# Score products of four row strips in one call, and a new order of every attention step

## What was changed

TensorE issues the scores of all four strips in one call, in the order of the two halves c and the four strips g. In layer 2 the causal mask goes into the banks first, and the scores are added to it. The call waits for all four copies of the step before. All engines' lists are put in a new order: ScalarE does the four exponent groups of a tile in a row; the tokens of the tile after next are turned at a step's end; the residual is added one step earlier. GpSimd does the second norm in layer 1, in two instructions, and in layer 0 the copy of the turned tokens, for all but the last four tiles. The keys' release is counted per half.

```diff
+            def normalise2(b, p):                                  # GpSimd
+                t = NB + b
+                pool.wait_ge(s_rs2, t + 1)
+                wait(pool, s_xl, t)
+                stand(12)
+                pool.tensor_tensor(XL[:, b, :], X[:, b, :], mv2[p][:, 0:1].broadcast_to([P, D]), ALU.subtract).then_inc(s_cen, 1)
+                pool.wait_ge(s_cen, b + 1)
+                stand(13)
+                pool.tensor_tensor(XL[:, b, :], XL[:, b, :], rstd2[p][:, :].broadcast_to([P, D]), ALU.mult).then_inc(s_xl, 1)
...
+            def keep_turned(b, p):                                 # GpSimd
+                pool.wait_ge(s_fTe, b + 1)
+                pool.tensor_copy(xT_all[:, :, bass.ds(b * P, P)], xfT[p][:, :, :]).then_inc(s_xall, 1)
...
-                    if before:                                     # ScalarE, step
-                        exponents(t - 1, 3, q)
-                    if following is not None:
-                        tokens_out(following, t + 1, q)
-                    if for_ffn:
-                        ffn_tokens_out(phase, b - 4, p)
                     exponents(t, 0, p)
-                    if following is not None:
-                        keys_out(following, t + 1, q)
...
                     exponents(t, 1, p)
-                    if before:
-                        reciprocals_out(t - 1, q)
+                    if for_ffn:
+                        ffn_tokens_out(phase, b - 4, p)
                     exponents(t, 2, p)
+                    exponents(t, 3, p)
                     if following is not None:
+                        keys_out(following, t + 1, q, t if before else 0)
                         queries_out(following, t + 1, q)
+                        reciprocals_out(t, p)
+                    if second is not None:
+                        tokens_out(second, t + 2, p)
...
+                    if before is not None:                         # VectorE, step
+                        reciprocals(t - 1, q)
+                        repeat_reciprocals(t - 1, q)
+                        probs_out(t - 1, 3)
+                    maxima(t, 0)
+                    route(2 if places else 1)
+                    maxima(t, 1)
+                    if before is not None:
+                        heads_out(t - 1, q)
+                    maxima(t, 2)
+                    route(1 if places else 2)
...
+                    maxima(t, 3)
...
+                    if second is not None:
+                        stats_of(x, bx, p)
...
+                    probs_out(t, 0)
...
+                    if before is not None:
+                        residual(stream[before], t - 1, at(b, -1))
...
+                    probs_out(t, 1)
...
                     if second is not None:
                         normalise(x, t + 2, bx, p)
                     if before3 is not None:
                         normalise2(before3, at(b, -3), q)
...
                     if following is not None:
                         values_out(following, t + 1, q)
+                    probs_out(t, 2)
+                    if layer != 1 and neighbour(layer, b, -4) == layer:
+                        logits_out(phase, b - 4, p)
...
-            def scores(layer, t, half, p):                         # TensorE
-                groups = range(2 * half, 2 * half + 2)
-                if half == 0:
-                    pe.wait_ge(s_Kbd, DC * t + DC)
-                    pe.wait_ge(s_Qe, t + 1)
-
-                wait(pe, s_PT, NG * (t - 1) + 2 * half + 2)
+            def scores(layer, t, p):
+                if layer == 2:
+                    for g in range(NG):
+                        wait(pe, s_PT, NG * (t - 1) + g + 1)
+                        pe.matmul(ps_S[g][:, :].rearrange("p (h k) -> p h k", h=HG), ident_b[:, :],
+                                  causal[:, :].unsqueeze(1).broadcast_to([P, HG, P]), start=True, stop=False,
+                                  skip_group_check=True)
+                pe.wait_ge(s_Qe, t + 1)
+                wait(pe, s_PT, NG * t)
                 for c in range(DC):
-                    for g in groups:
+                    pe.wait_ge(s_Kbd, DC * t + c + 1)
+                    for g in range(NG):
                         rows = slice(RG * g, RG * g + RG)
...
+                    if before is not None:                         # TensorE, step
+                        spread_reciprocals(t - 1, q, t + 1, NB * phase + b - 4 if read else 0)
+                    scores(layer, t, p)
+                    if before is not None:
+                        weigh_values(t - 1, 1, q)
                     if following is not None:
                         keys(following, t + 1, q, t - 1 if before is not None else t0)
+                    if for_ffn:
+                        turn_ffn(phase, b - 4, p, t, t + 1)
+                    if following is not None:
+                        queries(following, t + 1, q)
+                    turn_probs(t, 0)
+                    if before is not None:
+                        output(before, t - 1, q)
...
                     turn_probs(t, 1)
+                    if following is not None:
+                        values(following, t + 1, q, t if before is not None else t0, NB * phase + b - 3 if for_ffn else 0)
                     weigh_values(t, 0, p)
+                    turn_probs(t, 2)
+                    if for_ffn:
+                        logits(phase, b - 4, p, ps_F, t + 2 if following is not None else t + 1)
+                    turn_probs(t, 3)
+                    if second is not None:
+                        tokens(second, t + 2, p, k)
```

More of the change, by code:

```diff
@@ L259, in build @@
         s_xl = sem("s_xl")
+        s_cen = sem("s_cen")
         s_fT = sem("s_fT")
@@ L636, in step @@
                         rstd2_of(t0 + b - 3, q)
+                    if ended == 1:
+                        normalise2(at(b, -3), q)
+                    if layer == 1 and neighbour(layer, b, 3) == 1:
+                        fetch_outputs(b + 3, q, k)
                     if neighbour(layer, b, 2) is not None:
                         rstd_of(t0 + b + 2, p)
-                    if layer == 1 and neighbour(layer, b, 3) == 1:
-                        fetch_outputs(b + 3, q, k)
                     pool.wait_ge(s_xn, t0 + b + 1)
                     add_out_bias(layer, b)
+                    if layer == 0 and neighbour(layer, b, -4) == layer:
+                        keep_turned(b - 4, p)
                     if neighbour(layer, b, 1) is not None:
@@ L819, in affine_out, with keys_out @@
                 return i
-            def keys_out(layer, t, p):
+            def keys_out(layer, t, p, outputs):
                 act.wait_ge(s_K, t + 1)
                 wait(act, s_Kbd, DC * (t - 1))
+                wait(act, s_res, outputs)
                 for c in range(DC):
-                    i = act.activation(Kt[p][:, c, :], ps_B[:, P * c:P * c + P], ACT.Identity,
-                                       bias=vec[:, 4 * layer + 2 + c:4 * layer + 3 + c])
-                i.then_inc(s_Ke, 1)
+                    act.activation(Kt[p][:, c, :], ps_B[:, P * c:P * c + P], ACT.Identity,
+                                       bias=vec[:, 4 * layer + 2 + c:4 * layer + 3 + c]).then_inc(s_Ke, 1)
             def queries_out(layer, t, p):
@@ L907, in attention @@
                         weight_out(2)
-                    keys_out(layer, t0, 0)
+                    keys_out(layer, t0, 0, 0)
                     queries_out(layer, t0, 0)
@@ L911, in attention @@
                         weight_out(3)
+                    tokens_out(layer, t0 + 1, 1)
                 for b in range(FIRST):
@@ L1082, in normalise2 @@
             def normalise2(layer, b, p):
+                if layer == 1:
+                    return
                 t = NB * layer + b
                 dve.wait_ge(s_rs2, t + 1)
[L1085 to L1090, removed]
+                f = NB * (layer // 2) + b
+                wait(dve, s_fT, f - 1)
+                wait(dve, s_kept, f - 1)
+                dve.tensor_scalar(xf[p][:, :], stream[layer][:, b, :], mv2[p][:, 0:1], rstd2[p][:, :],
                                   ALU.subtract, ALU.mult).then_inc(s_xl, 1)
@@ L1094, in logits_out @@
                 f = NB * phase + b
-                if phase == 0:
+                if phase == 0 and isinstance(b, int) and b >= NB - 4:
                     dve.wait_ge(s_fTe, f + 1)
@@ L1299, in step @@
                             dve.wait_ge(s_xl, NB + bx + 1 if layer == 1 or b < 3 else 2 * NB)
+                    maxima(t, 3)
+                    if places:
+                        assert steps[0] >= RT[phase][0] + CHOICE[phase]
+                        ranks_out(phase, 0)
+                    if second is not None:
+                        stats_of(x, bx, p)
                     if before2 is not None:
                         x2, bx2 = stream[before2], at(b, -2)
-                        residual(x2, t - 2, bx2)
```

(69 more changed lines are left out.)

23 lines of the change are left out of this document (4 added, 19 removed).

## The program it belongs to

```python
x = x + attention0(layernorm(x), ctx, ctx)     # layer 0, then a routed FFN of 16 experts
x = x + experts0(layernorm(x))
x = x + attention1(layernorm(x), ctx, ctx)     # layer 1
x = x + block(x)                               # layer 2: causal self attention, 8 experts
# attention, per head:
scores = einsum('bthd,bshd->bhts', wq, wk) / sqrt(16)
probs  = softmax(scores)
attn   = einsum('bhts,bshd->bthd', probs, wv)
return attn.reshape(b, t, d) @ wo + bo
# layernorm: (x - mean) / sqrt(var + eps)
```

## The kernel as it stood

| | before |
|---|---|
| median of three executions | 1040.74 us (1039.59 to 1042.75) |
| the profiled execution | 1039.23 us, span 1037.6 us |
| TensorE busy | 917.8 us, 88% of the span |
| VectorE / ScalarE / GpSimd busy | 569.7 / 569.4 / 416.3 us |
| span 50 to 150 us (layer 0), TensorE / VectorE busy | 98.65 / 84.74 us |
| span 450 to 500 us (layer 1), TensorE / VectorE busy | 47.21 / 46.10 us |
| granted TensorE clock, mean | 0.954 |
| chain that ended last | PE 69%, DVE 9%, ACT 6%, issue 6%, POOL 5% |

### Profiler output for the unedited kernel

How to read it: one execution, slowest core, us unless ns; L and a number is a source line. 1 busy time by engine, 2 the same in 40 slices (tenths; PEclk the granted TensorE clock), 3 DMA queues, 4 the chain that set the end, 5 groups by cost and what they waited for, 6 DMA issues and landing times.

```text
span 1037.6 us, 22942 instructions
## 1 busy us (share of the span) xinstructions
PE 917.8 (88%) x6730; PEld 734.0 (71%) x6731; DVE 569.7 (55%) x1446; ACT 569.4 (55%) x2254; POOL 416.3 (40%) x747
## 2 busy tenths in 40 slices
PE   6999999698897699999999999972479999999995
PEld 5788877455776577777777777752468888888884
DVE  3788898673444599999877887967001101111111
ACT  5788877401222476777778888851324443544442
POOL 4433235540341664655234333385143223243232
PEclk9999999899999799999999999995689999999998
DMA  6622131162675111111003100024364223342321
GB/s 203 187 67 77 51 123 52 52 229 65 207 232 169 56 43 37 42 30 31 2 2 127 69 15 11 17 95 120 85 193 115 40 31 90 74 118 42 113 41 26
DMA packets 70198, 87.67 MB, mean 84 GB/s; under 512 B 12805, under 2 KB 61133, under 8 KB 70125
## 3 DMA queue, kind: packets, MB, share of 16 engines
q0 software_dynamic: 17744, 41.20, 14.7%
q1 hardware_dynamic: 44064, 37.67, 12.1%
q10 hardware_dynamic: 8316, 7.91, 2.4%
HBM read 51.39 MB, written 36.66 MB: 85 GB/s over the span
## 4 chain that ended last, share of the span: by engine, by line
PE 69%; DVE 9%; ACT 6%; issue 6%; POOL 5%; DMA 3%; ACTq 1%; POOLq 0%; DVEq 0%; SPq 0%
PE bank L1887 12%; PE bank L1896 11%; PE bank L1602 7%; PE bank L1616 6%; PE bank L1646 4%; ACT Pr L845 4%; PE bank L1630 4%; PE bank L1579 3%; POOL xg_d L692 3%; PE bank L1587 3%; PE bank L1572 2%; PE bank L1844 2%; PE bank L1824 2%; PE bank L1848 2%; PE bank L1856 2%
## 5 line engine op out<-in xcount | busy, mean ns | idle before, releaser
L845 ACT ACTIVATE Pr<-bank,negm 128x128 f32<-128x128 f32 x768 | 274.7, 385 | 53.1 <-DVE negm L1033 48.9
L845 ACT ACTIVATION_READ_ACCUMULATOR Pr<-bank,negm 128x1 f32 x768 | 171.8, 224 | 0.0
L1887 PE MATMUL bank<-room,w 128*128 128x256 f32 (+1 forms) x672 | 156.8, 362 | 13.1 <-issue 9.8
L1519 DVE TENSOR_TENSOR room<-bank,b_cur 128x512 f32<-128x512 f32 x21 | 14.5, 692 | 262.1 <-PE bank L1896 242.1
L1887 PEld LDWEIGHTS bank<-room,w 128*128 128x128 f32 x672 | 123.1, 196 | 31.7 <-issue 11.4
L1033 DVE TENSOR_REDUCE negm<-bank 128x4 f32<-128x512 f32 x192 | 130.8, 683 | 24.5 <-PE bank L1609 11.9
L1040 DVE COPY PT<-bank 128x512 f32<-128x512 f32 x192 | 129.9, 677 | 9.8 <-PE bank L1616 3.5
L1616 PE MATMUL bank<-ident,Pr 128*128 128x128 f32 x768 | 114.8, 278 | 10.9 <-ACT Pr L845 10.8
L1602 PE MATMUL bank<-room,Qt 32*128 32x256 f32 x768 | 108.7, 400 | 3.1 <-DVE PT L1040 3.0
L1616 PEld LDWEIGHTS bank<-ident,Pr 128*128 128x128 f32 x768 | 89.0, 141 | 29.4 <-ACT Pr L845 17.2
L569 POOL TENSOR_TENSOR note<-eps 128x1 f32<-128x1 f32 x60 | 13.6, 226 | 212.0 <-DVE room L1524 149.1
(11 more groups left out here) (271 smaller groups left out, 1733.9 us busy)
## 6 DMA issues: line engine op xcount, KB each, us to landing
w<-in_L_ffn_e_w POOLq DMA_DIRECT2D x16, 1024.0 KB, 7.5
yg_d<-zeros SPq DMA_DIRECT2D x32, 256.0 KB, 2.7
XL<-xg_d SPq DMA_DIRECT2D x23, 256.0 KB, 3.1
room<-xg_d SPq DMA_DIRECT2D x22, 265.0 KB, 2.8
yg_d<-XL ACTq DMA_DIRECT2D x22, 256.0 KB, 2.7
ctx<-in_ctx SPq DMA_DIRECT2D x32, 128.0 KB, 2.1
xg_d<-zeros SPq DMA_DIRECT2D x8, 265.0 KB, 4.7
xg_d<-zeros SPq DMA_DIRECT2D x8, 256.0 KB, 3.8
```

The lines of the kernel that those rows point to most:

```text
L845: i = act.activation(Pr[g % 2][:, j, :], ps_S[g][:, P * j:P * j + P], ACT.Exp, bias=negm[g][:, j:j + 1], accum_out=sums[p][:, h:h + 1])
L1887: m = pe.matmul(ps_h[f % 4][:, 0:n], w1[p][:, c, P * f:P * f + P], xgT[:, c, 0:n], start=(c == 0), stop=(c == DC - 1))
```

## On the chip

The edit cost 2.4% of the run time.

| | before | after |
|---|---|---|
| median | 1040.16 us (4 runs; 1038.63 to 1042.75) | 1066.83 us (4 runs; 1063.46 to 1067.55) |
| ratio to before | | 1.0245 (95% interval 1.0217 to 1.0274) |
| span of the profiled execution | 1037.6 us | 1065.9 us |
| PE / DVE / ACT / POOL busy | 917.8 / 569.7 / 569.4 / 416.3 us | 894.0 / 553.3 / 556.7 / 443.3 us |
| granted clock, mean | 0.954 | 0.936 |

The kernel became 2.45% slower, although TensorE, VectorE and ScalarE all work less. The first fence is from the page of after, its costliest groups (busy, mean ns | idle before, releaser); the second is its windows, with columns as in the earlier trace rows.

A forecast was written before the change was run, and what follows sets the result against it. Layer 2 was bounded by TensorE (about 9.9 us a step), VectorE (9.9) and a closed loop (9.4). Savings per step of 0.65, 0.5 and 0.3 us in layers 2, 0 and 1, times 16, made 23 us: 1018 us, range 992 to 1045.

The forecast's parts named there:

- a gain of 23 us from the ordinary steps: Attention layers: a step saves 0.65 us in layer 2, 0.5 in layer 0, 0.3 in layer 1, times 16.
- Four strips side by side save 1.0 us of TensorE a step: Score products: two calls of 1.13 us together take about as long as one, saving about 1.0 us a step.
- The closed loop takes 9.4 us: Scores 1.15 us, maximum 0.68, four exponent groups of about 1.45, transposition 0.6, copy 0.68, semaphores 0.5: about 9.4 us.
- about 1.0 was reckoned: Every attention step: VectorE idles about 1.0 us between the last copy of probabilities and the first maximum.
- 10.3 was forecast: Layer 2's step: about 10.3 us from 10.96, as three limits of 9.4 to 9.9 us won't mesh perfectly.
- Taking the second norm off VectorE pays for its idle time in layer 1: Layer 1: VectorE's relief of about 0.9 us is eaten by its idle time; 0.3 us a step is saved.
- The other side: Slower kernel: waiting exponent groups and VectorE's fixed order add 0.4 us a step, 1060 us; slower by over 0.3%: 0.19.

## Looking back

### Why the prediction was wrong

**The main cause of the slower time** is that the router's work for the first eight tiles, which VectorE does inside the last steps of layers 0 and 2, is hidden far less than before. The last four steps of those layers took 108.1 us in all, 84.9 before the change. With that routing put behind the last step in both orders they took 83.1 and 77.4 us. So of 23.2 us lost there, 17.5 come with the routing. The whole kernels then took 1058.0 us in the new order and 1061.6 in the old, but 8.5 us of that lie between layers 0 and 1, outside attention; inside it the new order stayed 10.5 us longer, against 27.2 before the routing was moved. The prediction had no term for these steps at all: it took one ordinary step of each layer times 16. Its other error, priced further down, is a gain of 23 us from the ordinary steps that didn't come. Together they make most of the 49 us between 1018 and 1066.8.

**How the routing's place costs.** In the old order TensorE was the full engine in layer 2 and VectorE had slack: the first eight tiles' routing cost 1.8 us there, though VectorE's instructions for it take about 6.7 us. In the new order the engines wait for each other in one loop, and the routing cost 14.0 us, more than its 8.2 us on VectorE (in layer 0: 5.5 us in the old order, 9.0 in the new). In layer 2's first routing step 2.3 us of pieces stand in front of the values' copy, which TensorE's logits wait for (2.44 us), and behind the logits the last turning, its copy and the next scores. With the pieces moved to where VectorE waits for the scores, and ScalarE's exponents for the router in front of the tile's first group, the kernel took 1055.9 us instead of 1066.8; layer 2's three intervals fell from 46.7 to 40.5 us, layer 0's didn't.

**The clock.** Behind those waits the granted clock was 0.50, and the next scores took 1.89 us instead of 1.15. It was at 0.50 for about 7 us in layer 0's last steps and 17 in layer 2's; in the old order for 3.4 us in layer 0's and never in layer 2's. Filler products held the clock at 1.00, but the kernel took 1062.7 us (ratio 1.0215, 1.0179 to 1.0251, against 1.0245, 1.0217 to 1.0274) and the steps of the three layers became 1.5 us longer, so how much of the loss is the clock's alone stays open.

**"Four strips side by side save 1.0 us of TensorE a step": right.** Their busy time fell from 108.7 to 57.4 us. The Trainium skill's "TensorEngine Tiling (Array Packing)" has four-fold row tiling for a contraction of 32 (When to Use Tiling), and under PSUM Bottleneck that the copy out of PSUM may then become the bottleneck; here what took over was the chain from one tile's exponents to the next one's, with VectorE, which copies, busy only 38.23 of 50 us.

**"The closed loop takes 9.4 us": wrong, and this is the step that failed for the ordinary steps.** The loop of scores, maximum, exponents, turning and copy was seen, but only its own links were added up. In layer 2 there are 4.7 us between two tiles' exponents where those links make 3.6, as the keys' and queries' copies (1.24 us), the turning of tokens that waits for them, and the four masks (0.96 us) stand in it as well, and the older tile's tokens (0.84 us) stand among the exponent groups. VectorE waits 2.06 us for the scores where about 1.0 was reckoned. The step stayed at 11.0 us where 10.3 was forecast. With the masks left out, layer 2's steps fell by 0.7 us and the kernel to 1052.2 us: an instruction on the loop counts even when its engine has idle time. Of the extra instructions only the masks were tested. The scores need the last copy of probabilities, which ends 0.9 us before they start, so the others can hold them back by about 0.2 us more (estimated from these two numbers); how the rest of the 11.0 us divides isn't shown. The forecast gain of 23 us was 0.4 us in layer 0's ordinary steps and a loss in the other two layers (2.9 us in layer 1, 1.7 in 11 steps of layer 2).

**"Taking the second norm off VectorE pays for its idle time in layer 1": wrong.** VectorE no longer set layer 1's pace: busy 46.10 of 50 us in the old order, it is at 40.74 in the new, and at 42.79 with the norm back on it. So put back, the norm made the kernel 1065.3 us, the same, and layer 1's 15 steps 1.7 us longer: it mostly filled a wait of 0.47 us. Layer 1 became 2.9 us slower, not 5 us faster. Which link of its loop causes those 2.9 us wasn't isolated.

**The last step.** It took 6.9 and 7.7 us in layers 0 and 2 in the old order and 10.9 and 11.1 in the new. The prediction didn't look at it; it is 7.4 us of the loss. 2.0 us of that went when the routing was moved behind the steps. The rest has no experiment; a likely reason is that a last step gives TensorE less work, which shortens a step that TensorE fills, but not the loop.

**The other side was named, with its mechanism too narrow.** The strongest way to a slower kernel was said to be VectorE's fixed order and turnings behind other products, at 0.4 us in each of 48 steps and 1060 us. The order is what cost, but 23.2 us of it in the last four steps each of layers 0 and 2, and not 0.4 us in every step. That 1060 us came near 1066.8 is in this respect luck.

### What to carry to other kernels

When a reorder makes one full engine's list into a loop of two or three engines that wait for each other, price the loop by following one tile's chain through every instruction that stands in front of its links in each engine's list, not by the chain's own links. Then price the special steps apart: work that hid in the slack of an engine can cost its full length and more once that engine's copies are links of the loop (here 14.0 us of time for 8.2 of work). And a product that is cheap by busy time (0.96 of 11.0 us) can count for most of its length (0.7 us a step when it was left out) if it stands between two tiles, whatever the engine's share of busy time.

### What the runs showed of the hardware

- Four row strips of 32, each with its own bank, ran 16 products of 256 columns in 1.15 us, where two strips needed 1.13 us for 8. The scores' busy time fell by 51.3 us, about the 1.0 us a step that was expected; TensorE's as a whole fell by 23.8 us.
- The clock followed waits of 1.1 and 2.4 us in one step: TensorE was busy 2.75 and 1.56 of 4 us in two windows, then 0.50 was granted. With filler products in these waits it stayed at 1.00.
- Small instructions of VectorE with two tensor inputs (128x64, 0.22 us as median) took 0.55 and 0.65 us while GpSimd spread the keys from 672.15 to 673.33 us and added the input from 673.29 to 674.01; a reduction of one tensor (128x64) beside the keys, at 672.88, took its usual 0.22. The Trainium skill's "GPSIMD Engine Reference" (1. Specifications) says that its SBUF interfaces are shared with VectorE, with contention for instructions with two SBUF inputs; the trace agrees. It lengthened the routing pieces just where they were on the loop: 0.76 of the 2.3 us, by the two differences to 0.22 us.
- One input didn't always save an instruction: VectorE's second norm (128x256, one tensor and two numbers per row) took 0.40 us in layer 0 of the old order, and 1.38 in layer 1, while GpSimd added the output bias and spread the keys (471.28 to 473.30 us).

The rows behind the last two points, the first two of after, the last of before:

```profile
672.15 1.18 POOL L613 TENSOR_TENSOR room<-Kt,pairmask 128x256 f32<-128x256 f32 x2 [0.50 <-ACT Kt L846]
673.29 0.72 POOL L640 TENSOR_TENSOR X<-X,XL 128x256 f32<-128x256 f32 x1
```

```profile
471.45 1.38 DVE L1090 TENSOR_SCALAR XL<-X,mv,rstd  x1
```
